# Two graph layers on one core: the messages of the second layer are split on two engines, one step later

### What does this kernel compute?

```python
edge_index = jnp.stack([src, dst])
x = _layernorm(x + _L0_gnn_ref(x, src, dst, edge_type_8, ...))   # first layer
def _L1_gnn_ref(x, edge_index, W1, b1, W2, b2):                  # second layer
    xs, xd = (x[src], x[dst])
    def reflection(a, b):
        h = jax.nn.relu(jnp.concatenate([a, b], axis=1) @ W1.T + b1)
        return h @ W2.T + b2
    def householder(v):
        vn = v / jnp.maximum(jnp.linalg.norm(v, axis=1, keepdims=True), 1e-12)
        return jnp.eye(d)[None] - 2.0 * vn[:, :, None] * vn[:, None, :]
    F_s = householder(reflection(xs, xd))
    F_d = householder(reflection(xd, xs))
    L_sd = -jnp.einsum('eki,ekj->eij', F_s, F_d)
    coef = deg_inv_sqrt[src] * deg_inv_sqrt[dst]
    msg_s = coef[:, None] * jnp.einsum('eij,ej->ei', L_sd, xd)
    msg_d = coef[:, None] * jnp.einsum('eji,ej->ei', L_sd, xs)
    out = x - jnp.zeros_like(x).at[src].add(msg_s) - jnp.zeros_like(x).at[dst].add(msg_d)
    return jax.nn.relu(out)
x = _layernorm(x + _L1_gnn_ref(x, edge_index, ...))
```

### What does the change do?

`split3` is taken apart. ScalarE makes the first part (`first`) and the second (`second`), VectorE the remainder between them (`rest`) and the third part, which a subtraction now writes as bf16 without a cast (`third`). All four belong to step `it - 1` and stand in the programs of step `it`: `first` at the head of ScalarE's step, `second` behind its first copies, `rest` ahead of `turned`, `third` ahead of `diffuse`. SyncE's store of a step's parts is issued one step later, behind the loads of that step. TensorE's program is as it was.

```diff
-SPANS = ((0, LAG), (LAG, LAST - 1), ...
+SPANS = ((0, 1), (1, LAG), (LAG, LAST - 1), ...
 # SyncE
+                    def stored(t, q):
+                        hold(sp, f["parts"], QUADS * t + q + 2)
+                        sp.dma_start(zrows[...t, q], wZp[:, q % 2, 0, ...]).then_inc(f[f"zst{q % 2}"], 16)
                     def step(it, t, q, mixed, expand):
...
                             window_places(it + 2)
                             tile(t + (q + 2) // QUADS, (q + 2) % QUADS, not expand)
-                        hold(sp, f["parts"], it + 2)
-                        sp.dma_start(zrows[...t, q], wZp[:, q % 2, 0, ...]).then_inc(f[f"zst{q % 2}"], 16)
+                        if q > 0 or not isinstance(t, int) or t > 0:
+                            stored(t + (q - 1) // QUADS, (q - 1) % QUADS)
 # ScalarE
+                    def first(it, y):
+                        hold(act, f["zz"], it + 2)
+                        nc.scalar.copy(both(wZp[:, y, :, :, 0, :]), both(wzz[:, :, :, :])).then_inc(f["c0"], 1)
+                    def second(it, y):
+                        hold(act, f["r1"], it + 2)
+                        nc.scalar.copy(both(wZp[:, y, :, :, 1, :]), both(wres[:, :, :, :])).then_inc(f["c1"], 1)
                     def step(it, t, q, mixed, expand):
                         y = q % 2
                         hold(act, f["work"], it + 1)
+                        first(it - 1, 1 - y)
                         for h in range(2):
                             act.wait_ge(f["xd_ps"], 2 * it + h + 1)
...
                             source_rows(it + LEAD, 1)
+                        second(it - 1, 1 - y)
                         act.wait_ge(f[f"tile{y}"], 16 * (2 * t + q // 2 + 1))
 # VectorE, end of diffuse(it, t, q)
                         dve.drain().then_inc(f["work"], 1)
                         hold(dve, f[f"zst{y}"], 16 * (2 * t + q // 2 + 1))
-                        split3(dve, lambda i: both(wZp[:, y, :, :, i, :]), both(wzz[:, :, :, :]), both(wres[:, :, :, :])).then_inc(f["parts"], 1)
+                        dve.sem_inc(f["zz"], 1)
+                    def rest(it, y):
+                        hold(dve, f["c0"], it + 2)
+                        nc.vector.tensor_tensor(both(wres[:, :, :, :]), both(wzz[:, :, :, :]), both(wZp[:, y, :, :, 0, :]), ALU.subtract)
+                        dve.drain().then_inc(f["r1"], 1)
+                    def third(it, y):
+                        hold(dve, f["c1"], it + 2)
+                        nc.vector.tensor_tensor(both(wZp[:, y, :, :, 2, :]), both(wres[:, :, :, :]), both(wZp[:, y, :, :, 1, :]), ALU.subtract)
+                        dve.drain().then_inc(f["parts"], 1)
 # VectorE's step
                                 transposed(it + LEAD + 1)
+                        rest(it - 1, 1 - q % 2)
                         if not isinstance(t, int) or it + 1 < ITERS:
                             turned(it + 1)
                         if mixed:
                             onehots(...)
                         places(it, q % 2)
+                        third(it - 1, 1 - q % 2)
                         diffuse(it, t, q)
```

More of the change, by code:

```diff
@@ L42 @@
 LAST = (BUCKETS - LEAD) // QUADS
-SPANS = ((0, LAG), (LAG, LAST - 1), (LAST - 1, LAST), (LAST, TILES - 1), (TILES - 1, TILES))
+SPANS = ((0, 1), (1, LAG), (LAG, LAST - 1), (LAST - 1, LAST), (LAST, TILES - 1), (TILES - 1, TILES))
 HC = CAP // 2
@@ L1311, in edge_network @@
             f = {n: sem("B_" + n) for n in (
-                "keyt", "keyf", "w", "wt", "wtc", "xd_ps", "xd", "v_sb", "sq", "zst0", "zst1", "zw", "added", "winb", "wst",
+                "keyt", "keyf", "w", "wt", "wtc", "xd_ps", "xd", "v_sb", "sq", "zst0", "zst1", "zw", "added", "winb", "wst", "zz", "c0", "r1", "c1",
                 "s_red", "run0", "run1", "oh", "ohfree", "s_ps", "s_sb", "src", "srcst",
@@ L1611, in window_places @@
                         sp.dma_start(wWT[:, :], wtrow[bass.ds(it, 1)].to_broadcast([P, KT * P])).then_inc(f["wt"], 16)
+                    def stored(t, q):
+                        hold(sp, f["parts"], QUADS * t + q + 2)
+                        sp.dma_start(zrows[bass.ds(t, 1), q].rearrange("o e k w -> (o e) k w"), wZp[:, q % 2, 0, :, :, :].rearrange("p k i m -> p k (i m)")).then_inc(f[f"zst{q % 2}"], 16)
                     def step(it, t, q, mixed, expand):
@@ L1623, in step @@
                             tile(t + (q + 2) // QUADS, (q + 2) % QUADS, not expand)
-                        hold(sp, f["parts"], it + 2)
-                        sp.dma_start(zrows[bass.ds(t, 1), q].rearrange("o e k w -> (o e) k w"), wZp[:, q % 2, 0, :, :, :].rearrange("p k i m -> p k (i m)")).then_inc(f[f"zst{q % 2}"], 16)
+                        if q > 0 or not isinstance(t, int) or t > 0:
+                            stored(t + (q - 1) // QUADS, (q - 1) % QUADS)
                     window_places(0)
@@ L1634, in window_sync @@
                     window_places(1)
+                    for b in range(2):
+                        places(b, b, 1)
                     for _ in steps(sp, step):
-                        for b in range(2):
-                            places(b, b, 1)
+                        pass
+                    stored(TILES - 1, QUADS - 1)
                     for b in range(MIXED + 2, BUCKETS):
@@ L1661, in source_rows @@
                         nc.scalar.copy(wZS[:, 512 * e:512 * (e + 1)], banks[e % 2][:, :]).then_inc(f["e_sb"], 1)
+                    def first(it, y):
[4 more added lines that the diff above has]
+                        nc.scalar.copy(both(wZp[:, y, :, :, 1, :]), both(wres[:, :, :, :])).then_inc(f["c1"], 1)
+                    both = lambda v: v.rearrange("p k j m -> p (k j) m")
                     def step(it, t, q, mixed, expand):
@@ L1721, in window_act @@
                         pass
+                    first(ITERS - 1, 1)
+                    second(ITERS - 1, 1)
                     for b in range(MIXED, BUCKETS):
@@ L1893, in diffuse @@
                         hold(dve, f[f"zst{y}"], 16 * (2 * t + q // 2 + 1))
-                        both = lambda v: v.rearrange("p k j m -> p (k j) m")
-                        split3(dve, lambda i: both(wZp[:, y, :, :, i, :]), both(wzz[:, :, :, :]), both(wres[:, :, :, :])).then_inc(f["parts"], 1)
-                    dve.sem_inc(f["parts"], 1)
+                        dve.sem_inc(f["zz"], 1)
+                    both = lambda v: v.rearrange("p k j m -> p (k j) m")
+                    def rest(it, y):
[6 more added lines that the diff above has]
+                        dve.drain().then_inc(f["parts"], 1)
+                    nc.vector.memset(wzz[:, :, :, :], 0.0)
+                    dve.drain().then_inc(f["zz"], 1)
                     for y in range(2):
@@ L1955, in window_dve @@
                         onehots(0, 0, 1)
+                    rest(ITERS - 1, 1)
+                    third(ITERS - 1, 1)
                     hold(dve, f["zw"], ITERS + 1)
```

### What does the profiler show before the change?

How to read it: one execution, slowest core, us unless ns; L and a number is a source line. 1 busy time by engine, 2 the same in 40 slices (tenths; PEclk the granted TensorE clock), 3 DMA queues, 4 the chain that set the end, 5 groups by cost and what they waited for, 6 DMA issues and landing times. The chain is left out here.

```text
span 6632.8 us, 181001 instructions
## 1 busy us (share of the span) xinstructions
PE 3721.3 (56%) x70387; PEld 2795.2 (42%) x70387; DVE 4596.7 (69%) x4704; ACT 3375.2 (51%) x5288; POOL 768.7 (12%) x794
## 2 busy tenths in 40 slices
PE   0002566666666666764367667666666666666620
PEld 0001454544544544543245455454545554544420
DVE  8902555555555555662268899999999999999951
ACT  5996666666666666621144444444444444444400
POOL 0001211111111111100000011111111111110010
PEclk9996677777677777785577778788887887886755
DMA  9304544444444544410577767777777777775422
GB/s 240 156 22 157 159 141 143 143 143 143 143 140 138 149 133 140 116 24 19 206 204 191 196 184 194 198 201 203 196 203 184 211 196 200 196 197 106 87 72 52
DMA packets 1517614, 1016.12 MB, mean 153 GB/s; under 512 B 1408792, under 2 KB 1409018, under 8 KB 1453031
## 3 DMA queue, kind: packets, MB, share of 16 engines
q1 hardware_dynamic: 1435320, 719.18, 43.4%
q0 software_dynamic: 45472, 260.14, 10.7%
q10 hardware_dynamic: 36102, 25.57, 1.5%
HBM read 715.71 MB, written 288.97 MB: 151 GB/s over the span
## 5 line engine op out<-in xcount | busy, mean ns | idle before, releaser
L943 PE MATMUL bank<-A_W,A_XM 128*128 128x128 bf16 x9600 | 791.1, 254 | 418.9 <-DVEq L1027 238.3
L943 PEld LDWEIGHTS bank<-A_W,A_XM 128*128 128x128 bf16 x9600 | 739.3, 115 | 593.1 <-issue 588.9
L1007 DVE TENSOR_SCALAR A_RB<-A_RB,lane 128x8192 bf16<-128x8192 bf16 x98 | 230.6, 2353 | 846.0 <-DMA A_RB<-relt 846.0
L882 ACT ACTIVATE A_junk<-A_RB 128x2048 bf16<-128x2048 bf16 x392 | 748.6, 1910 | 41.2 <-issue 4.8
L1026 DVE TENSOR_TENSOR A_XM<-A_X,A_MK 128x4096 bf16<-128x4096 bf16 x300 | 669.8, 2288 | 12.1 <-issue 7.7
L896 ACT COPY A_GS<-bank 128x512 f32<-128x512 f32 x800 | 463.9, 587 | 373.2 <-PE bank L943 335.5
L1689 ACT ACTIVATE B_H<-bank,b1c 128x512 f32<-128x512 f32 x800 | 484.7, 689 | 264.4 <-PE bank L1786 264.4
L1756 PE MATMUL bank<-B_XB,B_RB 128*128 128x32 bf16 x18816 | 514.4, 179 | 118.6 <-ACT B_ZS L1661 55.1
L1694 ACT ACTIVATE B_V<-bank,b2c 128x512 f32<-128x512 f32 x200 | 137.6, 688 | 834.5 <-PE bank L1795 834.5
L1756 PEld LDWEIGHTS bank<-B_XB,B_RB 128*128 128x128 bf16 x18816 | 497.2, 97 | 135.9 <-issue 129.0
L1733 PE MATMUL bank<-B_Zp,B_W 128*128 128x16 bf16 x9696 | 275.0, 173 | 486.7 <-DVE B_WinB L1851 473.9
(11 more groups left out here) (247 smaller groups left out, 6792.9 us busy)
## 6 DMA issues: line engine op xcount, KB each, us to landing
A_RB<-relt SPq DMA_DIRECT2D x98, 2048.0 KB, 7.4
B_RB<-relt SPq DMA_DIRECT2D x174, 1024.0 KB
B_WT<-reld SPq DMA_DIRECT2D x100, 1024.0 KB, 10.1
B_GB<-zs SPq DMA_DIRECT2D x100, 512.0 KB, 12.9
zd<-zeros SPq DMA_DIRECT2D x100, 384.0 KB
A_X<-zx SPq DMA_DIRECT2D x100, 384.0 KB, 9.2
zd<-B_Zp SPq DMA_DIRECT2D x100, 384.0 KB, 8.8
B_RB<-relt ACTq DMA_DIRECT2D x22, 1024.0 KB
```

What stands on the lines that cost most here:

```text
L882: last = nc.scalar.activation(ajunk[:, :], aRB[:, u, HC * LISTS // 2 * h:HC * LISTS // 2 * (h + 1)], ACT.Identity, accum_out=adeg[:, h, ba ...
L943: last = nc.tensor.matmul(banks[2 + c % 2][:, P * j:P * (j + 1)], aXM[:, y, i, k, :, :].rearrange("p t h -> p (t h)"), place_of(y, k), sta ...
```

### How long did it take before?

| | us |
|---|---|
| median of 3 runs (lowest to highest) | 6642.59 (6635.51 to 6645.47) |
| the profiled execution's own time | 6634.63 |
| its span | 6632.8 |
| VectorE busy in the span | 4596.7 (69%) |
| TensorE busy (matmuls) | 3721.3 (56%) |
| ScalarE busy | 3375.2 (51%) |
| 4600 to 5200 us of the span: VectorE, TensorE, ScalarE busy | 557.42, 408.70, 263.81 of 600 |
| second layer, write of `wzz` (line 1891, 200 instructions, two a step): first and last start | 3389.8 and 6320.7 |
| ScalarE copy of 128x512 fp32 (line 1661), mean | 0.587 |
| VectorE cast of 128x1024 (lines 250, 254, 258), mean in that stretch | 0.694 each |

### Did it help?

The kernel now needs 31.7% more time.

The kernel got slower by almost a third: 8749.81 us (8748.73 to 8759.68, four runs) against 6644.03, a ratio of 1.317 with a 95% interval of 1.316 to 1.319. Nearly all of it lies in the second layer: from the first write of `wzz` to the last it is 5030.5 us (3400.7 to 8431.2) where it was 2930.9 (3389.8 to 6320.7). That is 50.3 us a step where it was 29.3.

What follows compares the result with a forecast made beforehand. A ring through ScalarE, TensorE and VectorE was to bound the second layer: 16.1, 6.7 and 13.3 give 36.2 us, with copies less waits about 37.5. 100 steps take 3750 us instead of about 2930, 820 more: 7460 us, range 7300 to 7640.

Steps and rivals of the forecast that it cites:

- VectorE sets the pace before, because ScalarE and TensorE work ahead: Second layer, kernel before: VectorE hardly idles in a 30.19 us step; ScalarE's next copies start before VectorE's messages.
- ScalarE's step will begin with a wait for the messages, so that all that ran ahead runs behind: a ring: Second-layer step: ScalarE's first part waits for the previous messages; messages wait for squares, sums and the whole split.
- The ring is about 37.5 us: Second-layer step after the change: 36.2 us of chained work, plus two ScalarE copies, less waits, about 37.5 us.
- 16.1 from ScalarE's copies to the second first-layer product: ScalarE and TensorE, second-layer step: from the copies at 5039.39 to that product's end at 5055.53, 16.1 us.
- 6.7 from the sums to the squares: Second-layer step: from the start of the sums at 5032.04 to the end of the squares at 5038.78, 6.7 us.
- 13.3 for the messages: VectorE, second-layer step: the messages from 5012.91 to 5026.23, 13.3 us.
- some 1.4 for the two casts less waits: Second-layer step: two added ScalarE 128x1024 copies, about 1.2 us each, less about 1 us of waits for TensorE.
- VectorE's other work, about 15 us, is finished before the sums can start: VectorE, second-layer step: about 15 us done before the sums; their 6.75 us wait goes, saved casts buy nothing.
- A low clock would lengthen TensorE's part: TensorE in the ring: a lower clock would lengthen its part; no separate size given, range 7300 to 7640 us.
- The other way: Second layer: ScalarE's wait absorbed, VectorE still sets the pace, 1.7 us less a step, 6470 us; chance of faster 0.04.

### Why the prediction had the direction and the cause right and the size wrong

The main cause of the 2106 us is that the split was tied into the order of ScalarE and, one step late, into that of VectorE. What used to run beside the messages (ScalarE's copies, TensorE's products and the loads behind them) now waits for the messages, and the messages wait for it. Work that waits for itself in this way, from one step to the next, is called a ring here. With both ScalarE parts moved to the end of ScalarE's step, and nothing else, the kernel took 7591.75 us in place of 8749.81; with the remainder and the third part moved forward on VectorE, and nothing else, 7688.87; with both, 7116.41. With SyncE's edits alone (the store one step later, its first loads of places ahead of the loop) it took 6617.44: they are free of blame.

Point by point:

- *VectorE sets the pace before, because ScalarE and TensorE work ahead.* Right. In one step of 30.2 us it had no wait over 0.3 us, and ScalarE began its next step before VectorE began the messages.
- *ScalarE's step will begin with a wait for the messages, so that all that ran ahead runs behind: a ring.* Right. ScalarE waited 13.07 us at the head of its step, and every engine's busy share in the loop fell, VectorE's from 557 to 301 us of 600.
- *The ring is about 37.5 us: 16.1 from ScalarE's copies to the second first-layer product, 6.7 from the sums to the squares, 13.3 for the messages, some 1.4 for the two casts less waits.* The terms were right, but two were missing. A step after the change, from its first message product to the next, falls into these pieces by the trace: the messages, 13.6 us; ScalarE's first part and copies, 4.2; ScalarE's wait for the remainder, 9.7; on to the end of the second first-layer product, 13.6; the sums' wait for the third part, 5.3; sums to squares and first product, 6.3. That is 52.6. Without the two waits it is 37.6, the forecast ring almost to a tenth. A fit that close is partly luck: ScalarE's casts took 1.05 us where 1.2 was forecast, and TensorE's transposes of the edge rows 1.94 where they had taken 1.07.
- *VectorE's other work, about 15 us, is finished before the sums can start.* This is the step that failed: it put VectorE's waits in that stretch at nothing. The 15 us were VectorE's busy time in a kernel whose inputs were always there. After the change the inputs are late as well. ScalarE frees the banks late, so TensorE makes the second half of the source rows late, so the next one-hots are loaded late, and VectorE waits 8.4 us for them with the remainder standing behind. Then it waits 6.9 us more for TensorE's half block, with the third part standing behind. From the end of the messages to the end of the third part it took 32.4 us, 5624.9 to 5657.3, and not 15: some 14 busy, as forecast, and the rest waiting. In the last 13 steps, where no load of source rows is left, the first of these waits is not there and a step took 40.9 us where it took about 53 in the middle.
- *A low clock would lengthen TensorE's part.* Right and small. From 4600 to 5200 us the mean granted clock fell from 0.82 to 0.64 of full speed. TensorE's busy time in a step of that stretch went from 1.2 to 1.9 us for the transposes of the edge rows, from 2.4 to 3.3 for the first-layer products and from 2.9 to 3.2 for those of the second layer, and stayed at 2.7 for the sums: some 2 us of a step.
- *The other way: ScalarE's wait is absorbed and VectorE saves 1.7 us a step.* It did not occur. VectorE's busy time in the execution did fall, from 4596.7 to 4425.2 us, without worth, since VectorE was no longer the limit.

The loss is not, in the main, the price of the work on ScalarE. Its two casts take 1.05 us each, some 210 us in 100 steps if nothing hid them, and with the same casts and handoffs in another order the kernel was 1633 us faster. Nor is ScalarE needed for a loss: with all three parts on VectorE at the places of the change it took 7306.38 us, as VectorE then idled 6.5 us a step between the third part and the squares that the sums hold back. And the better places do not cure it: with all parts at the better of the places tried VectorE still waited 5.3 us in one step, and 10.1 in another, for a first part that ScalarE reached 18.6 us into its step in the first of them. Whether some other place on ScalarE would beat the kernel before was not tried.

The Trainium skill, "Perfetto Trace Analysis", section "Optimizing Scalar/DVE Operations", says that offloading work to ScalarE may make sense where VectorE is saturated. VectorE was (busy for 93% of a stretch), but here it did not: the change took 171 us of busy time from VectorE and added 2106 to the kernel.

What stays open: of the 25 us that SyncE's edits give alone, 10.5 lie in the sixteenth step, where a wait of 9.48 us for the loads moved ahead of the loop is gone. Another 10 lie in the 15 steps ahead of it, in which VectorE's waits for the squares fell from 30.9 to 23.6 us in all; whether the later store did that is not shown. Nor is it shown why TensorE idles for 4 to 5 us in every fourth step, which the kernel before hid and the kernel with both orders mended did not (38 to 39 us in place of about 34).

### What carries over to other kernels?

A saturated engine in a pipeline is saturated because the others run ahead of it; before an operation moves to another engine, follow in both programs, in order, what stands behind its wait, and ask whether that leads back to the engine that it waits for. Size such a ring with the waits for inputs that the ring itself makes late (loads, freed buffers), and not with the busy times of the kernel before. An operation that another engine's stage needs should not stand directly ahead of the work that waits for that stage: with the whole split on VectorE, VectorE idled 6.5 us a step for that. An engine that is ahead also hides idling elsewhere, and it comes to light when the slack goes.

### What did the runs show of the hardware that was not expected?

With the DMA engines less busy (0.45 in place of 0.77 of the stretch) the row load `B_WT` landed 7.3 us after its issue where it had taken 10.2, while the store of the parts took 12.5 where it had taken 9.0. With SyncE's edits alone, and the DMA engines about as busy as before (0.73 of the stretch), that store took 15.9: the longer time goes with its place right behind the loads. A ScalarE cast of 128x1024 from fp32 to bf16 in SBUF took 1.05 us, a VectorE cast 0.69, and a VectorE subtraction 1.22 with bf16 output as with fp32 output; so a subtraction that writes bf16 saves the whole cast behind it.
